# First layer: x of the next graph turned in 32x32 blocks by VectorE, its blocks placed by SBUF-to-SBUF transfers

## What was changed

Piece 0 and 1 of later graphs leave TensorE and ScalarE. At step 0 VectorE transposes x of the next graph within 32x32 blocks into `xc` (two instructions, one for each half), once step 0's masking is issued. The sync queue then issues 16 transfers, each of 32 partitions x 8 tiles x 32 channels (256 runs of 128 B, 32 KB), that put the blocks in place in `xT`. TensorE waits for all 16 before piece 2 at step 3. GpSimd's copy of x goes, and its bias addition reads `x_all`. VectorE's loop over graphs is unrolled; TensorE, ScalarE and GpSimd keep theirs, and the sync queue walks one of its own.

```diff
-    PREP = range(1, 7)
-    NP = len(PREP)
+    PREP = range(3, 7)
+    MADE = len(PREP)
+    NP = HALVES + MADE
+    PLACED = 16 * (P // 32) ** 2
...
+        def loaded(eng, b):
+
+            if isinstance(b, int) and b == 1:
+                eng.wait_ge(s["x_in1"], 16)
+            else:
+                eng.wait_ge(s["x_in"], 16 * (NB - 2))
 
...
+            def place_blocks(b):
+
+                done(sp, "x_left", b * NP + HALVES)
+                sp.sem_inc(s["passed"], 1)
+                turned = xc[:].rearrange("p (q t c) -> p q t c", q=4, c=32)
+                placed = xT[:].rearrange("p (t q c) -> p t q c", q=4, c=32)
+                for g in range(4):
+                    for q in range(4):
+                        sp.dma_start(placed[32 * q:32 * q + 32, :, g, :], turned[32 * g:32 * g + 32, q, :, :]).then_inc(s["xT_in"], 16)
+
+            def step(at, st):
+                if st == 0 and (later := at(st + STEPS)):
+                    place_blocks(later[0])
+
+            walk(sp, STEPS, 0, 0, step)
+
         @block.tensor
...
-                bank, x_t = (START[j], keep.x_all[:, 0:BC]) if start else (pX[:], xc[:])
+                bank = START[j] if start else pX[:]
...
-                    if j == 0:
-                        pe.wait_ge(s["x_cur"], b)
+                    if j == HALVES:
+                        pe.wait_ge(s["xT_in"], PLACED * b)
...
-                        last = nc.tensor.transpose(bank[:, cols], x_t[:, (4 * n + t) * P:(4 * n + t + 1) * P], keep.ident[:])
+                        last = nc.tensor.transpose(bank[:, cols], keep.x_all[:, (4 * n + t) * P:(4 * n + t + 1) * P], keep.ident[:])
...
-                act.wait_ge(s["x_ps"], b * NP + j + 1)
+                act.wait_ge(s["x_ps"], b * MADE + j + 1)
...
-            def take_x(b, par):
-                if isinstance(b, int) and b == 1:
-                    pool.wait_ge(s["x_in1"], 16)
-                else:
-                    pool.wait_ge(s["x_in"], 16 * (NB - 2))
-                    pool.wait_ge(s["x_ps"], (b - 1) * NP + 2)
-                    pool.wait_ge(s["xb_done"], b)
-                nc.gpsimd.tensor_copy(xc[:], keep.x_all[:, bass.ds(b * BC, BC)]).then_inc(s["x_cur"], 1)
-
-            def add_bias(b, par, x_t):
+            def add_bias(b, par):
                 if not isinstance(b, int) or b > 0:
-                    pool.wait_ge(s["x_cur"], b)
+                    loaded(pool, b)
                     free(pool, "y_done", (b - 1) * PAIRS)
-                nc.gpsimd.tensor_tensor(xb[:, par], x_t.rearrange("p (t c) -> p t c", c=C),
...
+            def turn_blocks(b):
+
+                loaded(dve, b)
+                done(dve, "x_left", b * NP)
+                dve.sem_inc(s["passed"], 1)
+                turned = xc[:].rearrange("p (q t c) -> p t q c", q=4, c=32)
+                for n in range(HALVES):
+                    nc.vector.transpose(turned[:, 4 * n:4 * n + 4], keep.x_all[:, b * BC + n * BANK:b * BC + (n + 1) * BANK]).then_inc(s["x_left"], 1)
+
...
                 if ahead := at(st + 3):
                     masked(*ahead)
+                if st == 0 and (later := at(st + STEPS)):
+                    turn_blocks(later[0])
...
-            walk(dve, STEPS, 3, 3, step)
+            walk_through(STEPS, 3, 3, step)
...
```

More of the change, by code:

```diff
@@ L356, in layer0 @@
         s = {n: m.sem(n) for n in (
-            "x_in0", "x_in1", "x_in", "bl_in", "zeroed", "ident_done", "neg_done", "w_in", "passed", "x_cur", "xb_done", "x_ps", "x_left",
+            "x_in0", "x_in1", "x_in", "bl_in", "zeroed", "ident_done", "neg_done", "w_in", "passed", "xT_in", "xb_done", "x_ps", "x_left",
             "hT_done", "hi_done", "s_ps", "t_done", "u_done", "l_done",
@@ L489, in step @@
                 if st in PREP and (later := at(st + STEPS)):
-                    prepare(later[0], later[1], PREP.index(st))
+                    prepare(later[0], later[1], HALVES + PREP.index(st))
                 if ahead := at(st + 3):
@@ L568, in _ @@
             pool.wait_ge(s["x_in0"], 16)
-            def take_x(b, par):
-                if isinstance(b, int) and b == 1:
-                    pool.wait_ge(s["x_in1"], 16)
-                else:
-                    pool.wait_ge(s["x_in"], 16 * (NB - 2))
-                    pool.wait_ge(s["x_ps"], (b - 1) * NP + 2)
-                    pool.wait_ge(s["xb_done"], b)
-                nc.gpsimd.tensor_copy(xc[:], keep.x_all[:, bass.ds(b * BC, BC)]).then_inc(s["x_cur"], 1)
-            def add_bias(b, par, x_t):
+            def add_bias(b, par):
                 if not isinstance(b, int) or b > 0:
-                    pool.wait_ge(s["x_cur"], b)
+                    loaded(pool, b)
                     free(pool, "y_done", (b - 1) * PAIRS)
-                nc.gpsimd.tensor_tensor(xb[:, par], x_t.rearrange("p (t c) -> p t c", c=C),
+                nc.gpsimd.tensor_tensor(xb[:, par], keep.x_all[:, bass.ds(b * BC, BC)].rearrange("p (t c) -> p t c", c=C),
                                         bo[:, None, :].broadcast_to([P, NT, C]), ALU.add).then_inc(s["xb_done"], 1)
@@ L593, in step @@
             def step(at, st):
-                if st == 0 and (later := at(st + STEPS)):
-                    take_x(later[0], later[1])
                 if st == 4 and (later := at(st + STEPS)):
-                    add_bias(later[0], later[1], xc[:])
+                    add_bias(later[0], later[1])
                 if (behind := at(st - 4)) and behind[2] % 2 == 1:
@@ L607, in _ @@
             nc.gpsimd.memset(minus[:], -1.0).then_inc(s["minus_one"], 1)
-            add_bias(0, 0, keep.x_all[:, 0:BC])
+            add_bias(0, 0)
             walk(pool, STEPS, 0, 4, step)
```

## The program it belongs to

```python
h = einsum('bnc,cd->bnd', x, W) + b_lin
scores = einsum('bnd,bmd->bnm', h, h) * graph[None, :, :]
scores = where(scores == 0.0, NEG, scores)
attention = softmax(scores, axis=2)
out = einsum('bnm,bmd->bnd', attention, h) + b
x = layernorm(x + out, axis=-1)
```

## Baseline

| | before |
|---|---|
| time, median | 1457.15 us |
| the profiled execution: time, span | 1457.73 us, 1455.9 us |
| TensorE busy | 1404.2 us (96%) |
| VectorE busy | 1029.7 us (71%) |
| ScalarE busy | 877.6 us (60%) |
| GpSimd busy | 310.7 us (21%) |
| granted TensorE clock, mean | 0.988 |
| 90 to 120 us (first layer): TensorE, VectorE, ScalarE, GpSimd busy | 30.00, 26.32, 18.63, 11.82 us |

### Its profile

One profiled execution on the slowest core, in us unless ns is written; L12 is line 12 of the kernel. 1 busy time (PEld: TensorE's weight loads), 2 busy tenths in 40 slices (PEclk: granted clock), 3 DMA queues, 4 the chain that ended last, 5 costly groups with the idle time before them and its releaser, 6 DMA issues. The chain is left out here.

```text
span 1455.9 us, 27370 instructions
## 1 busy us (share of the span) xinstructions
PE 1404.2 (96%) x9876; PEld 1104.5 (76%) x9876; DVE 1029.7 (71%) x2044; ACT 877.6 (60%) x1568; POOL 310.7 (21%) x524
## 2 busy tenths in 40 slices
PE   6999999999999999999979878999999999999997
PEld 4899999988888888888868646666666666666665
DVE  5988888863332342252278687898989999999896
ACT  3666666662132141141143566898989898989896
POOL 2234333430010010020082014022221212121112
PEclk9999999999999999999999998999999999999999
DMA  7000000010000000000000005434251515152510
GB/s 235 1 1 1 0 0 0 0 40 0 1 1 0 0 0 0 0 0 0 0 1 1 0 0 116 120 67 135 55 150 41 153 38 152 38 152 59 140 32 16
DMA packets 39679, 63.59 MB, mean 44 GB/s; under 512 B 4896, under 2 KB 22688, under 8 KB 39584
## 3 DMA queue, kind: packets, MB, share of 16 engines
q1 hardware_dynamic: 39072, 61.29, 16.1%
q0 software_dynamic: 512, 1.05, 0.4%
HBM read 39.26 MB, written 18.87 MB: 40 GB/s over the span
## 5 line engine op out<-in xcount | busy, mean ns | idle before, releaser
L1772 DVE CUSTOM_DVE_ANT_0 l_e_s<-l_pS,keep_neg_a 128x1024 f32<-128x1024 f32 x256 | 311.4, 1217 | 19.0 <-PE l_pS L1619 18.8
L1707 ACT ACTIVATE l_e_s<-l_e_s,l_rmin 128x1024 f32<-128x1024 f32 x256 | 296.3, 1158 | 11.8 <-DVE l_rmin L1772 9.7
L1602 PEld LDWEIGHTS l_pE<-keep_ident,l_e_s 128*128 128x128 f32 x2048 | 222.1, 141 | 92.5 <-issue 80.4
L1602 PE MATMUL l_pE<-keep_ident,l_e_s 128*128 128x128 f32 x2048 | 280.7, 279 | 2.6 <-ACT l_et L1715 1.5
L1619 PE MATMUL l_pS<-l_k,l_q 128*128 128x512 f32 x512 | 191.9, 456 | 5.2 <-DMA l_q<-l_lo_s 5.2
L1715 ACT COPY l_et<-l_pE 128x512 f32<-128x512 f32 x256 | 148.8, 581 | 31.0 <-PE l_pE L1602 29.2
L1781 DVE COPY l_et<-l_pE 128x512 f32<-128x512 f32 x192 | 131.9, 687 | 17.1 <-PE l_pE L1602 17.0
L525 ACT ACTIVATE l_e_s<-l_e_s,l_rmin 128x1024 f32<-128x1024 f32 x64 | 73.8, 1153 | 113.2 <-DVE l_rmin L647 113.2
L1633 PE MATMUL l_pV<-l_et,l_v_n 128*32 128x256 f32 x2048 | 136.4, 385 | 0.0
L461 PEld LDWEIGHTS l_pV<-l_h_n,l_et 128*128 128x128 f32 x992 | 119.3, 191 | 7.3 <-DVE first_y L661 1.9
L461 PE MATMUL l_pV<-l_h_n,l_et 128*128 128x128 f32 x992 | 121.6, 276 | 0.3 <-DVE first_y L661 0.2
(11 more groups left out here) (259 smaller groups left out, 2775.6 us busy)
## 6 DMA issues: line engine op xcount, KB each, us to landing
l_k<-k_stage SPq DMA_DIRECT2D x28, 512.0 KB, 8.5
l_q<-q_stage SPq DMA_DIRECT2D x56, 256.0 KB, 5.2
keep_x_all<-in_x SPq DMA_DIRECT2D x8, 512.0 KB, 7.1
l_a_f<-in_adj SPq DMA_DIRECT2D x8, 512.0 KB, 10.5
out_x<-l_y SPq DMA_DIRECT2D x32, 128.0 KB, 1.9
k_stage<-l_hi_s SPq DMA_DIRECT2D x7, 512.0 KB, 2.7
k_stage<-l_lo_s SPq DMA_DIRECT2D x7, 512.0 KB, 3.6
q_stage<-l_hi_s SPq DMA_DIRECT2D x7, 512.0 KB, 2.7
```

Source lines behind the costliest of these rows:

```text
L1602: last = nc.tensor.transpose(pE[k][:, j * P:(j + 1) * P], e_s[:, st % 4, (4 * k + j) * P:(4 * k + j + 1) * P], keep.ident[:])
L1707: nc.scalar.activation(e_s[:, st % 4, :], e_s[:, st % 4, :], ACT.Exp, bias=rmin[:, st:st + 1], scale=-1.0, accum_out=rsum[:, st // 8, st % ...
L1772: nc.vector.tensor_tensor_reduce(out=e_s[:, st % 4, :], in0=pS[st % 2][:].rearrange("p a b -> p (a b)"), in1=keep.neg_a[:, 2 * ib + i2, :] ...
```

## Forecast, written ahead of the run

The prediction took TensorE, never resting in the first layer's steady part, as the bound. Stalls of about 3.5 us per graph, net of 0.94 us of transposes saved, gave +17.5 us over seven graphs: 1475 us, range 1454 to 1510.

## On the chip

New time over old: 1.0256, so slower.

| | before | after |
|---|---|---|
| time, median | 1457.06 us | 1496.2 us (1493.25 to 1496.41, four runs) |
| ratio | | 1.0256, 95% interval 1.0238 to 1.0274 |
| the profiled execution: time, span | 1457.73, 1455.9 us | 1493.25, 1491.4 us |

The change makes the kernel 2.6% slower, by 39.1 us of the medians. The profiled execution of after is the quickest of the four, 35.5 us of span above that of before, and the sums from the trace are held against those 35.5 us. It was granted a mean TensorE clock of 0.981, the other three 0.978 or 0.979. On a span of some 1494 us that makes an estimated 3 to 4.5 us more lost to the clock; they took about 3 us longer.

The account below looks back on a forecast made before the run.

Parts of the forecast that it names:

- TensorE bounds the layer, and VectorE mostly waits for its scores: First layer's steady part: TensorE never rests at full clock; VectorE's waits are 16.0 us between 40 and 270 us.
- VectorE's two transposes cost an estimated 1.3 us per graph: VectorE, each graph: two 128x512 transposes take 1.3 us, which its waits of some 2.5 us per graph can just hold.
- 16 issues take 9.4 to 10.2 us: Sync queue, each graph: 16 transfers issued one after another; the last lands 2.0 us after its issue.
- TensorE wants it about 8 us after the turning: TensorE at step 3: needs the whole xT near 110.5 us, blocks turned at about 102.9 or 102.3 us; stall about 3.5 us.
- The two ways to the time of the issues: Sync queue: two 64 KB issues in 1.15 us gave 9.4 us for 16; 4096 runs of 128 B gave 10.2 us.
- short runs cost half as much again: Transfers into xT: if short runs cost half as much again, the kernel would be 50 us slower.
- Net of 0.94 us for the transposes: TensorE, each of seven graphs: stall of about 3.5 us less transposes saved gives +2.5 us, +17.5 us in all.
- If nothing else came of it the kernel would end near 1450.6 us: Whole kernel: only TensorE's removed transposes count, 0.94 us per graph, 6.6 us in all.
- without a stall at 1451 us: Strongest way to a faster kernel: 16 transfers land within 8 us, under 0.4 us each; faster by over 0.3% had chance 0.15.
- two issues in 1.15 us: Sync queue: two issues of 64 KB took 1.15 us, from which 16 were put at about 9.4 us.
- two operations at half of 1.22 us: VectorE: each 128x512 transpose put at half of a 1024-wide operation's 1.22 us, estimated as 1.3 us per graph.

## Afterwards

### Why the prediction was right about the direction and wrong about the size

The main cause of the slower kernel is that TensorE stands still in each of seven graphs until 16 transfers, issued one after another by one queue, have put x in place, and that its clock is halved for some microseconds around the end of most of these stops. The stops were 26.2 us and the half clock 11.6 us; less the 6.6 us of transposes that TensorE no longer makes, and with 2.9 us more of waits for ScalarE's copies, that is 34.1 of the 35.5 us between the profiled spans. The kernel went from 1457.06 to 1496.2 us. With the same turning and the same transfers started a graph earlier it took 1459.3 us, and with the transfers and TensorE's wait alone put into the kernel before it took 1505.2 us, its stops of 32.3 us and its half clock of 14.2 us accounting for the 45.8 us between the spans.

Point by point, with what the prediction said first:

- *TensorE bounds the layer, and VectorE mostly waits for its scores.* Right for the kernel before. After the change VectorE's waits for scores rose with TensorE's stops, from 16.0 to 46.1 us between 40 and 270 us.
- *VectorE's two transposes cost an estimated 1.3 us per graph, and its waits can hold that.* Right for step 0, where the change puts them: the pair took 1.29 us in the timeline, and added alone to the kernel before, they left it at 1457.6 us against 1457.35 us. In the kernel that turns a graph earlier, at step 5, VectorE's finish of a pair of row tiles came 0.9 us late in each graph with a turning.
- *16 issues take 9.4 to 10.2 us and the last lands 2.0 us later, so `xT` is complete 11.5 to 12 us after the turning; TensorE wants it about 8 us after the turning and stands still for about 3.5 us per graph.* Right, with two small misses that cancel in part: in one graph the issues took 10.94 us and TensorE went on 12.5 us after the turning, but it also came to that point later, 8.5 us after the turning. The stop was 3.7 us in the mean (26.2 / 7). The two ways to the time of the issues were not equally good. One was a time per issue, the other a time per run of 128 B. With half the runs in each of the 16 transfers the issues took 11.36 us and the kernel 1490.7 us, so it is the issue that costs, some 0.6 to 0.7 us each. With the wait alone in the kernel before, 12 transfers instead of 16 made it 2.5 us shorter per graph, about 0.6 us for each. That "short runs cost half as much again" was no danger.
- *Net of 0.94 us for the transposes, the stop makes +2.5 us per graph, +17.5 us in all.* This is the step that failed. It took the cost of a stop to be its length, and put the clock at nothing without a reason. The profile of before showed a clock of 1.00 all through the steady part, where TensorE never rested; the term left out was what a rest does to the clock. At six of the seven stops the granted clock went to 0.50 (1.2 of 2.4 GHz) for 3 to 7 us, and a product of 128x512 took 0.63 us instead of 0.40 us. That is 11.6 us. The stops less the transposes made 19.6 us, near the forecast of 17.5; the clock brings that to 31.2 us, and the longer waits for ScalarE's copies, also not in the forecast, to 34.1 us.
- *If nothing else came of it the kernel would end near 1450.6 us, and without a stall at 1451 us.* The saving of 6.6 us on TensorE was not collected even without the stops. With the turning a graph earlier no stop was left and the kernel took 1459.3 us. TensorE waited 3.0 us longer in the start, and 0.9 us per graph for the row tiles that VectorE finished late behind the turning, nearly all of the 0.94 us saved. Whether the saving can be had with the turning at another step was not tried.

Two of its sums are a little off and change little: two issues in 1.15 us make 9.2 us for 16, not 9.4, and two operations at half of 1.22 us make 1.2 us, not 1.3.

The range of 1454 to 1510 us held the result; the predicted 1475 us had under half of the measured rise.

The Trainium skill says in the page Perfetto Trace Analysis, section Matmul Optimizations, that the matmul engine scales its power with how much it is used, and that products should therefore run back to back. The trace agrees, read so that a stop costs more than its length: 26.2 us of stops brought 11.6 us of lost clock.

### What to carry to other kernels

A stop of an engine that was never idle is priced with what comes after it: here 1 us of TensorE's stops cost about 1.4 us ((26.2 + 11.6) / 26.2). Half clock counts only from the end of the stop on; what lies before it is in the stop already. A chain of transfers issued by one queue is counted in issues (here 0.6 to 0.7 us each) and held against the time from its source being ready to its first reader; its bytes and its short runs did not matter here. When work is moved from the bounding engine to one that is 90% busy, look not only at that engine's sum of idle time but at the one result that the bounding engine needs soonest. How late that result came is read from the weight loads, 0.9 us here, where TensorE's busy time with its modelled ends showed half a microsecond.

### What the runs showed of the hardware

- TensorE's clock fell to half at a stop as short as 2.07 us, and not at stops of 1.54 to 1.61 us (with 12 transfers to wait for). One stop of 3.47 us, the last of the changed kernel, had full clock behind it, as this timeline row shows; the same product takes 0.63 us at half clock.

```profile
290.96 1.12 PE L451 MATMUL l_pX<-l_xT,l_w_f 128*128 128x512 f32 x2 [3.47 <-DMA l_xT<-l_xc]
...
292.14 0.39 PE L470 MATMUL l_pS<-l_hT_lo,l_hT_hi 128*128 128x512 f32 x1
```

- So the length of a stop alone does not tell whether the clock falls: three stops of 3.48 us came with a fall and one of 3.47 us did not, and with half the runs per transfer three stops of 3.21 to 3.23 us did and one of 3.21 us did not. What decides it these runs do not show.
- SBUF-to-SBUF transfers of 256 runs of 128 B took about as long to issue as those of 128 runs: medians of 611 and 601 ns, with the DMA engines busy for 0.32 of the time in between for the longer ones. The Trainium skill says of short pieces, in the page DMA: Bandwidth & Descriptors, section Why small descriptors are slow (HBM only), that transfers from SBUF to SBUF do not suffer the penalty of those with HBM. The issue times are in keeping with that; the same bytes in longer runs were not measured here.
- A transpose by VectorE of 128x512 fp32 within 32x32 blocks takes 685 ns, as long as a subtraction of that width (683 ns in the changed kernel).
